# Delta-rule state turned to [row, key] order, and half of its state-query sum moved from TensorE to GpSimd

### What does this kernel compute?

```python
def step(S, inp):
    q_t, k_t, v_t, beta_t = inp
    retrieval = jnp.einsum('bhij,bhj->bhi', S, k_t)
    S = S + jnp.einsum('bhi,bhj->bhij', beta_t * (v_t - retrieval), k_t)
    o_t = jnp.einsum('bhij,bhj->bhi', S, q_t)
    return (S, o_t)
_, out_t = lax.scan(step, S0, (q, k, v, beta))
return x + scan_out @ w_out + b_out
```

### What was edited?

The state is laid out (h, i, j), j innermost, and with it the products, the outer product and the retrieval sum, whose value stands now as a 17th element of each row. GpSimd, after its state-query product, adds the upper half of j to the lower half, reading at a stride of 16 elements and writing 8 planes; TensorE sums 8 planes in place of 16. The rows of chunk c+2 are loaded in turn c, behind the projection's stores and loads, in place of those of chunk c+1 at its start.

```diff
-        mk = [sb(f"mk{n}", [128, DH + 1, HD]) for n in range(2)]
-        mqp = [sb(f"mqp{n}", [128, 4, HD * DH]) for n in range(2)]
+        mk = [sb(f"mk{n}", [128, HD, DH + 1]) for n in range(2)]
+        mq = [sb(f"mq{n}", [128, HD * DH]) for n in range(2)]
+        fold = [sb(f"fold{n}", [128, 4, HD * DH // 2]) for n in range(2)]
...
-        def planes(x):
-            return x.rearrange("p (j h i) -> p j h i", h=HH, i=DH)
+        def heads(x):
+            return x.rearrange("p (h i j) -> p h i j", h=HH, i=DH)
         def along_i(x):
-            return x.rearrange("p (h j) -> p j h", h=HH).unsqueeze(3).broadcast_to([128, DH, HH, DH])
+            return x.rearrange("p (h j) -> p h j", h=HH).unsqueeze(2).broadcast_to([128, HH, DH, DH])
...
             def body(c, prep, delta, post, routed, loads=True):      # SyncE
-                if prep:
-                    load_h2(c + 1)
                 if post:
...
                 if prep:
                     project_io(c + 1)
+                if prep and loads:
+                    load_h2(c + 2)
...
                     # GpSimd, value and steps
-                V.tensor_scalar(mk[t % 2][:, DH, :], D[c.par][:, t, 2 * HD:3 * HD], -1.0, None, ALU.mult).then_inc(s_vin, 1)
+                V.tensor_scalar(mk[t % 2][:, :, DH:DH + 1], D[c.par][:, t, 2 * HD:3 * HD].unsqueeze(2), -1.0, None, ALU.mult).then_inc(s_vin, 1)
...
+                    wait(pool, s_fold, c.of(CH, t - 1))
+                    pool.wait_ge(s_st, c.of(CH, t + 1))
+                    V.tensor_tensor(heads(mq[t % 2][:]), heads(S[:]), along_i(D[c.par][:, t, 0:HD]), ALU.mult).then_inc(s_mq, 1)
                     n = t // OB
                     wait(pool, s_red, c.of(NOB, n - 1))
-                    pool.wait_ge(s_st, c.of(CH, t + 1))
-                    V.tensor_tensor(planes(mqp[(c.par + n) % 2][:, t % OB, :]), planes(S[:]), along_i(D[c.par][:, t, 0:HD]), ALU.mult).then_inc(s_mq, 1)
+                    pool.wait_ge(s_mq, c.of(CH, t + 1))
+                    x = mq[t % 2][:].rearrange("p (r j) -> p j r", j=DH)
+                    out = fold[(c.par + n) % 2][:, t % OB, :].rearrange("p (j r) -> p j r", r=HD)
+                    V.tensor_tensor(out, x[:, 0:DH // 2], x[:, DH // 2:], ALU.add).then_inc(s_fold, 1)
...
                     # TensorE, reduce_steps
-                for j in range(DH):
-                    last = V.matmul(out, ident[:], x[:, :, j, :], start=j == 0, stop=j == DH - 1)
+                for j in range(DH // 2):
+                    last = V.matmul(out, ident[:], x[:, :, j, :], start=j == 0, stop=j == DH // 2 - 1)
...
                     # VectorE, step
-                V.tensor_reduce(rk[:], mk[t % 2][:].rearrange("p j r -> p r j"), AX.X, ALU.add).then_inc(s_rk, 1)
+                V.tensor_reduce(rk[:], mk[t % 2][:], AX.X, ALU.add).then_inc(s_rk, 1)
```

More of the change, by code:

```diff
@@ L1186, in phase_delta @@
         ss, inv = sb("ss", [128, CH * HH]), sb("inv", [128, CH * HH])
+        xw = [sb(f"xw{n}", [128, E8, C]) for n in range(2)]
         S, ou = (sb(n, [128, HD * DH]) for n in ("state", "outer"))
-        mk = [sb(f"mk{n}", [128, DH + 1, HD]) for n in range(2)]
-        mqp = [sb(f"mqp{n}", [128, 4, HD * DH]) for n in range(2)]
-        brest = [mqp[n][0:3].rearrange("p t n -> p (t n)")[:, 0:NB] for n in range(2)]
-        bias = mqp[0][0:3].rearrange("p t n -> p (t n)")[:, NB:2 * NB]
+        mk = [sb(f"mk{n}", [128, HD, DH + 1]) for n in range(2)]
+        mq = [sb(f"mq{n}", [128, HD * DH]) for n in range(2)]
+        fold = [sb(f"fold{n}", [128, 4, HD * DH // 2]) for n in range(2)]
+        brest = [fold[n][0:3].rearrange("p t n -> p (t n)")[:, 0:NB] for n in range(2)]
+        bias = xw[0][0:3].rearrange("p e n -> p (e n)")[:, 0:NB]
         rk, u = sb("rk", [128, HD]), sb("u", [128, HD])
@@ L1203, in phase_delta @@
         mask, mr, wm = sb("mask", [128, NT3, E8]), sb("mr", [128, NT3]), sb("wm", [128, NT3, E8])
-        xw = [sb(f"xw{n}", [128, E8, C]) for n in range(2)]
         xt = [sb(f"xt{n}", [128, 2, CT, 128]) for n in range(2)]
@@ L1226, in phase_delta @@
             "weighted", "xt_done", "xt_evac", "out_summed", "out_evac", "out_stored"))
-        s_red, s_oev = sem("o_reduced"), sem("o_evac")
+        s_red, s_oev, s_fold = sem("o_reduced"), sem("o_evac"), sem("mq_folded")
         s_l1, s_l3, s_lstep, s_lrt, s_lkb, s_st, s_mq, s_pv, s_pv3, s_nd, s_vin, s_rk = (sem(n) for n in (
@@ L1258, in schedule @@
                 body(Turn(c), True, True, c >= 1, c >= 2)
-            with eng.Fori(0, (NCH - 1 - 3) // 2) as it:
+            with eng.Fori(0, (NCH - 3 - 3) // 2) as it:
                 for k in range(2):
                     body(Turn(3 + k, it), True, True, True, True)
+            body(Turn(NCH - 3), True, True, True, True)
+            body(Turn(NCH - 2), True, True, True, True, False)
             body(Turn(NCH - 1), False, True, True, True)
@@ L1288, in prologue @@
                 project_io(Turn(0))
+                load_h2(Turn(1))
             def project_io(k):
@@ L1303, in project_io, with body @@
                                  proj_rows[bass.ds(k.of(CH, 0), CH), :, g * 4 * HD:(g + 1) * 4 * HD].rearrange("t b n -> b t n")).then_inc(s_dl[k.par], 16)
-            def body(c, prep, delta, post, routed):
-                if prep:
-                    load_h2(c + 1)
+            def body(c, prep, delta, post, routed, loads=True):
                 if post:
@@ L1388, in steps @@
                         value(c, t + 1)
+                    wait(pool, s_fold, c.of(CH, t - 1))
+                    pool.sem_inc(s_turn, 1)
+                    pool.wait_ge(s_st, c.of(CH, t + 1))
+                    pool.sem_inc(s_turn, 1)
+                    V.tensor_tensor(heads(mq[t % 2][:]), heads(S[:]), along_i(D[c.par][:, t, 0:HD]), ALU.mult).then_inc(s_mq, 1)
                     n = t // OB
@@ L1584, in reduce_steps @@
             def reduce_steps(c, n):
-                pe.wait_ge(s_mq, c.of(CH, min(OB * (n + 1), steps_of(c))))
+                pe.wait_ge(s_fold, c.of(CH, min(OB * (n + 1), steps_of(c))))
                 if n < 2:
@@ L1591, in reduce_steps @@
                     out = pt[1][:, OB * HD:2 * OB * HD]
-                x = mqp[(c.par + n) % 2][:].rearrange("p t (j r) -> p t j r", j=DH)
-                for j in range(DH):
-                    last = V.matmul(out, ident[:], x[:, :, j, :], start=j == 0, stop=j == DH - 1)
+                x = fold[(c.par + n) % 2][:].rearrange("p t (j r) -> p t j r", r=HD)
+                for j in range(DH // 2):
+                    last = V.matmul(out, ident[:], x[:, :, j, :], start=j == 0, stop=j == DH // 2 - 1)
                 last.then_inc(s_red, 1)
@@ L1812, in step @@
                 _, k, _, b = (col(n) for n in range(4))
-                l_step.mark(V.tensor_tensor(planes(mk[t % 2][:, 0:DH, :].rearrange("p j r -> p (j r)")), planes(S[:]), along_i(k), ALU.mult))
+                l_step.mark(V.tensor_tensor(mk[t % 2][:, :, 0:DH].rearrange("p (h i) j -> p h i j", h=HH), heads(S[:]), along_i(k), ALU.mult))
                 l_step.wait()
                 dve.wait_ge(s_vin, c.of(CH, t + 1))
-                V.tensor_reduce(rk[:], mk[t % 2][:].rearrange("p j r -> p r j"), AX.X, ALU.add).then_inc(s_rk, 1)
+                V.tensor_reduce(rk[:], mk[t % 2][:], AX.X, ALU.add).then_inc(s_rk, 1)
                 dve.wait_ge(s_rk, c.of(CH, t + 1))
                 l_step.then(V.tensor_tensor(u[:], rk[:], b, ALU.mult))
-                l_step.then(V.tensor_tensor(planes(ou[:]), u[:].rearrange("p (h i) -> p h i", h=HH).unsqueeze(1).broadcast_to([128, DH, HH, DH]),
+                l_step.then(V.tensor_tensor(heads(ou[:]), u[:].rearrange("p (h i) -> p h i", h=HH).unsqueeze(3).broadcast_to([128, HH, DH, DH]),
                                             along_i(k), ALU.mult))
```

### What does the profiler show before the change?

How to read it: one execution, slowest core, us unless ns; L and a number is a source line. 1 busy time by engine, 2 the same in 40 slices (tenths; PEclk the granted TensorE clock), 3 DMA queues, 4 the chain that set the end, 5 groups by cost and what they waited for, 6 DMA issues and landing times. The chain is left out here.

```text
span 2959.9 us, 29194 instructions
## 1 busy us (share of the span) xinstructions
PE 2330.9 (79%) x9134; PEld 1627.4 (55%) x9134; DVE 1871.8 (63%) x2270; ACT 1045.7 (35%) x1974; POOL 893.8 (30%) x709
## 2 busy tenths in 40 slices
PE   4888788888888228999943569878888888888888
PEld 3555455555555126666631346657665576656776
DVE  3665666666664482000015899888988889888941
ACT  2554554455444001222202133334433443334432
POOL 0121111111112003423322445444444444544420
PEclk6898988888888657999976678989898899988998
DMA  2000000000000100323221212212222021221200
GB/s 80 13 14 13 26 13 13 17 23 13 13 22 10 72 1 19 91 72 72 54 65 55 52 49 57 64 34 51 50 58 62 28 57 46 62 58 33 51 16 10
DMA packets 105323, 119.10 MB, mean 40 GB/s; under 512 B 35096, under 2 KB 95593, under 8 KB 102940
## 3 DMA queue, kind: packets, MB, share of 16 engines
q1 hardware_dynamic: 88264, 101.93, 12.2%
q0 software_dynamic: 11520, 10.85, 2.2%
q10 hardware_dynamic: 5460, 5.41, 0.6%
HBM read 68.60 MB, written 49.52 MB: 40 GB/s over the span
## 5 line engine op out<-in xcount | busy, mean ns | idle before, releaser
L1394 POOL TENSOR_TENSOR d_mqp<-d_state,d_qkvb 128x1024 f32<-128x1024 f32 x165 | 434.6, 2634 | 575.9 <-DVE d_state L1822 575.9
L289 POOL TENSOR_TENSOR tmp<-tmp 128x330 f32<-128x330 f32 x128 | 135.5, 1072 | 825.0 <-ACT tmp L538 825.0
L1534 PE MATMUL d_py<-d_wex,d_xt 128*128 128x256 f32 x1344 | 335.7, 400 | 35.9 <-ACT d_xt L1693 35.9
L1816 DVE TENSOR_REDUCE d_rk<-d_mk 128x64 f32<-128x1088 f32 x165 | 336.1, 2037 | 17.6 <-POOL d_mk L1378 1.6
L1534 PEld LDWEIGHTS d_py<-d_wex,d_xt 128*128 128x128 f32 x1344 | 258.2, 200 | 84.6 <-ACT d_xt L1693 50.9
L1813 DVE TENSOR_TENSOR d_mk<-d_state,d_qkvb 128x1024 f32<-128x1024 f32 x165 | 204.1, 1237 | 16.0 <-issue 11.8
L1594 PE MATMUL d_po<-d_mqp,d_ident 128*128 128x256 f32 x896 | 205.4, 389 | 11.1 <-POOL d_mqp L1394 11.1
L1822 DVE TENSOR_TENSOR d_state<-d_state,d_outer 128x1024 f32<-128x1024 f32 x165 | 202.1, 1225 | 6.1
L1819 DVE TENSOR_TENSOR d_outer<-d_u,d_qkvb 128x1024 f32<-128x1024 f32 x165 | 202.1, 1225 | 5.7
L1594 PEld LDWEIGHTS d_po<-d_mqp,d_ident 128*128 128x128 f32 x896 | 175.0, 196 | 42.7 <-POOL d_mqp L1394 12.2
L1425 PE MATMUL d_pj<-d_wqkvb,d_nt 128*128 128x512 f32 x336 | 194.4, 706 | 0.0
(11 more groups left out here) (267 smaller groups left out, 3984.8 us busy)
## 6 DMA issues: line engine op xcount, KB each, us to landing
proj_rows<-d_pr SPq DMA_DIRECT2D x42, 512.0 KB, 2.6
d_qkvb<-proj_rows SPq DMA_DIRECT2D x56, 384.0 KB, 6.4
e_w<-in_w SPq DMA_DIRECT2D x8, 1028.0 KB
e_w<-in_w SPq DMA_DIRECT2D x8, 1024.0 KB
d_h<-acc_rows SPq DMA_DIRECT2D x42, 128.0 KB
o_rows<-d_o SPq DMA_DIRECT2D x56, 96.0 KB, 2.0
d_otm<-o_rows SPq DMA_DIRECT2D x42, 128.0 KB, 2.9
out_dram<-d_outb ACTq DMA_DIRECT2D x41, 128.0 KB
```

Source lines behind the costliest of these rows:

```text
L1394: V.tensor_tensor(planes(mqp[(c.par + n) % 2][:, t % OB, :]), planes(S[:]), along_i(D[c.par][:, t, 0:HD]), ALU.mult).then_inc(s_mq, 1)
L1534: last = V.matmul(py[:, 0:C], xt[q % 2][:, n // CT, c, :], wex[:, c, e * C:(e + 1) * C], start=False, stop=q == 3 and n == 2 * CT - 1)
L1816: V.tensor_reduce(rk[:], mk[t % 2][:].rearrange("p j r -> p r j"), AX.X, ALU.add).then_inc(s_rk, 1)
```

### How fast was the old version?

| | |
|---|---|
| time, median of 3 runs | 2959.36 us (2957.42 to 2961.32) |
| profiled execution, its time / its span | 2961.74 us / 2959.9 us |
| busy in the span: PE, DVE, ACT, POOL | 2330.9, 1871.8, 1045.7, 893.8 us |
| busy from 1600 to 2800 us: PE, DVE, ACT, POOL | 988.75, 1067.81, 437.37, 566.89 us; granted TensorE clock 0.88 |
| busy from 2121 to 2214 us: PE, DVE, ACT, POOL | 81.10, 81.94, 36.10, 43.62 us |
| d_mqp, GpSimd L1394 | 165 of 2634 ns |
| d_rk, VectorE L1816 | 165 of 2037 ns |
| d_mk, d_outer, d_state, VectorE L1813, L1819, L1822 | 165 each of 1237, 1225, 1225 ns |
| sums of planes, TensorE L1594 | 1344 matmuls, 205.4 + 128.6 us busy |

### What was predicted before the run?

The prediction took turns between VectorE's two-operand instructions and GpSimd's to bound the step: 165 x 0.95 = +157 us, less about 55 of row waits and 10 of router waits, +90, so 3050 us, range 2910 to 3150.

### What happened to the run time?

Change in run time: +6.3%.

The kernel with the change takes 3148.2 us (median; 3145.09 to 3162.05) against 2960.34 us before (2957.42 to 2972.83): a ratio of 1.0626, 95% interval 1.0601 to 1.0652. It is slower by 188 us.

The account below looks back on a forecast made before the run.

Parts of the forecast that it names:

- VectorE's two-operand instructions and GpSimd's exclude each other: In the recurrence step, a two-operand VectorE instruction and a GpSimd one take turns; the reduction runs beside the product.
- a shorter reduction gives nothing: On VectorE, the reduction is hidden under GpSimd's product; the next two-operand instruction still awaits GpSimd's end, so no gain.
- the sum of turns: A step before the change: 1.24 + 2.00 + 0.23 + 1.24 + 1.24 plus some 0.2 for the value, about 6.2 us.
- the add costs half of the product: GpSimd's new add of 512 elements takes an estimated 1.0 us and needs a turn of its own each step.
- 7.15 us a step: Predicted step length of the recurrence with the new add's turn, against about 6.2 us before.
- the worse one: Case worse than forecast: GpSimd's strided add takes 1.5 to 2 us, and the kernel 3130 us and more.
- an estimate of 1.35 for neighbours: VectorE's reduction of 1088 elements over neighbours would take about 1.35 us, from the key reduction's 953 ns for 768.
- the product stays at 2.00 us: GpSimd's state-query product in each step was counted at 2.00 us.
- 55 us of row waits and 10 of router waits go: Over the kernel, waits for rows fall by about 55 us and router waits by 10.
- The way to the other side: Engines overlap more, VectorE alone sets a step at 5.5 us, time ends near 2835 us; faster had chance 0.17.
- 123 us off the reduction: Within the case ending near 2835 us, VectorE's quicker reduction takes 123 us off the time.
- +157 for longer steps: Over the recurrence, 165 steps each 0.95 us longer add 157 us.

### Why the prediction had the side right and the size wrong

The main cause of the 188 us: VectorE and GpSimd take turns, and the add that the change puts on GpSimd needs a turn in every step of the recurrence. With the add taken out and all else kept, the kernel took 2893.2 us, a ratio of 0.9776 to the kernel before; with it, 3148.2, a ratio of 1.0626. The rest of the change thus gained 67 us; an add over solid runs of neighbours cost 127 (the kernel with it took 3019.9 us), and reading at a stride another 128.

- *That VectorE's two-operand instructions and GpSimd's exclude each other* was right. The state update takes 3.09 us beside the strided add, 2.18 beside the same add over solid runs, and 1.23 without it. Replaced by an instruction of one operand, it took 1.22 us right beside the add, and the product after it was held up in its place.
- *That a shorter reduction gives nothing, since GpSimd's product fills the same time* came out to some 0.1 us a step: the reduction fell from 2.04 to 1.29 us, and without the add a step still took 6.07 us against 6.18. But this was partly luck. Before the change the reduction was not hidden: in a step of that trace it ended 0.29 us after the product (2163.79 against 2163.50), and VectorE's five instructions filled 6.16 of the step's 6.18 us by themselves, so that the sum of turns, 6.15 us, agreed with the step without setting it. Had the product stayed as it was, a step would have gained about 0.4 us (an estimate: d_u ends some 0.1 us after the product, so at about 2163.6 in place of 2164.0). The new layout made the product longer and took most of that.
- *That the add costs half of the product, 1.0 us, for half of its elements* is the step that failed. It takes about 2.0 us (from the end of the outer product, which held it up, to its own end), and 2.18 us in the one place where nothing held it. It reads at a stride of 16 elements, 64 bytes; over two solid runs of neighbours it took 1.1 us, a step 7.03 us and the kernel 3019.9. The forecast's 7.15 us a step and 3050 us come near that kernel. The prediction had named the true case as the worse one ("the strided add takes 1.5 to 2 us, 3130 and more") and gave it no place in its sum. The warning stood in the profile of before: the reduction at a stride took 2.03 us against an estimate of 1.35 for neighbours, and the prediction used this for VectorE but not for GpSimd's add. The Trainium skill, page "GPSIMD Engine Reference", section "7. Performance pitfalls for Q7 kernels", says that GpSimd pays about half as much again per element for reads more than 8 bytes apart; here the whole add took about 1.8 times as long, and the measurement decides.
- *That the product stays at 2.00 us* was a smaller miss: in the new layout it takes 2.34 us where nothing holds it up. Why was not tried.
- *That 55 us of row waits and 10 of router waits go* was nearly right in size, for VectorE's idle time fell by 55.8 us. It is not the loads alone that do it: the kernel before with the earlier loads alone gained only some 20 us, since the router then waited 45.4 us for TensorE in place of 11.9. In the kernel with the loads, the layout and the halved sums, but no add, it waited 15.3. Which of the two brought that down was not tried.
- *The way to the other side*, with VectorE alone setting a step at 5.5 us, did not come: a step without the add took 6.07. Its 123 us off the reduction do not follow from 2.03 and 1.35 us, which give 112 over 165 steps; the reduction lost 123.9 in fact, because it fell to 1.29.

The sum in VectorE's busy time over the whole run: d_state +208.7 us (410.8 - 202.1), d_u +84.2 (121.4 - 37.2), d_mk +43.0 (247.1 - 204.1), the reduction -123.9 (212.2 - 336.1), other instructions at the ends of the chunks about +32; together +244.0. Less 55.8 of idle time this is the 188.2 us. The forecast had +157 for longer steps and -65 for waits: nearly the whole miss lies in the longer steps.

### What carries over to other kernels?

Where VectorE and GpSimd work in one loop on SBUF, add up the bare times of GpSimd's instructions and of the VectorE instructions that are held up by them: the loop was about as long as that sum here (7.92 us a step for 1.24 + 2.2 + 0.2 + 1.24 + 2.0 + 1.24 = 8.1), however idle GpSimd had looked (30% busy before). Work moved to GpSimd from an engine that was not the limit lengthened the loop here by nearly its bare time: 1.85 us a step for the strided add of about 2.0, 0.96 for the solid one of 1.1. Only beside an instruction of the other kind did it cost less: with the state update made one of one operand, a step fell by 0.9 us. Before pricing a GpSimd or VectorE instruction from another of its kind, compare the strides at which they read, not only the elements.

### What did the runs show of the hardware that was not expected?

Two operands are not the whole rule of who is held up. VectorE's timeline in the trace after the change, at the end of one chunk and of the last:

```profile
2211.19 1.56 DVE L1848 TENSOR_SCALAR d_ss<-d_ss 128x48 f32<-128x48 f32 x1
...
2221.17 0.18 DVE L1875 TENSOR_TENSOR d_lgs<-d_py,d_mx 128x24 f32<-128x24 f32 x1
...
2224.59 1.73 DVE L1882 TENSOR_SCALAR d_mask<-d_lgs 128x24 f32<-128x24 f32 x1
...
3050.11 0.18 DVE L1879 TENSOR_REDUCE d_sm<-d_ex 128x3 f32<-128x24 f32 x1 [0.29 <-ACT d_ex L1742]
3050.32 0.18 DVE L1880 RECIPROCAL d_rc<-d_sm 128x3 f32<-128x3 f32 x1
```

and GpSimd's at those times:

```profile
2210.36 2.34 POOL L1397 TENSOR_TENSOR d_mq<-d_state,d_qkvb 128x1024 f32<-128x1024 f32 x1
...
2221.10 2.34 POOL L1397 TENSOR_TENSOR d_mq<-d_state,d_qkvb 128x1024 f32<-128x1024 f32 x1 [5.45 <-DVE d_state L1833]
2223.61 2.67 POOL L1405 TENSOR_TENSOR d_fold<-d_mq 128x512 f32<-128x512 f32 x1 [0.18 <-POOL d_mq L1397]
...
3048.55 2.18 POOL L1405 TENSOR_TENSOR d_fold<-d_mq 128x512 f32<-128x512 f32 x1 [0.18 <-POOL d_mq L1397]
```

d_lgs has two operands, one of them in PSUM (d_py, TensorE's output memory), and runs in 0.18 us in the middle of GpSimd's product. The small reduction d_sm and the reciprocal d_rc run in 0.18 us each in the middle of an add that nothing else holds up. But the two TENSOR_SCALAR instructions, with one tensor each, are held up until GpSimd's instruction ends: 48 elements in 1.56 us, 24 in 1.73, where the same two took 0.19 and 0.18 us at their shortest in the same trace. No run here changed one of these instructions by itself.

A read at a stride cost both engines: VectorE's reduction of 1088 elements took 2037 ns at a stride of 64 elements and 1286 over neighbours, GpSimd's add of 512 about 2.0 us at a stride of 16 and 1.1 over neighbours.
